# Merged weights and bias rows on TensorE, and per-head logarithms and exponentials on ScalarE, in a six-stage network kernel

### What is the reference?

```python
_, top_idx = jax.lax.top_k(sim, M)                     # M = 8
...
det = jnp.linalg.det(gram)
log_det = jnp.log(jnp.where(valid, det, 1.0) + 1e-06)
score = SIGN * log_det / float(s + 1) ** ALPHA
dot = jnp.einsum('cnd,d->cn', K, q_i) / HS ** 0.5
w = jax.nn.softmax(dot, axis=1)
out_s = jnp.einsum('cn,cnd->cd', w, V)
...
probs = jax.nn.softmax(scores / TEMP)
y_soft = probs @ outs
```

### What does the change do?

Memory attention: the products Wq Wk^T and Wv Wo are formed once at the start of the stage, so that the normalised tokens themselves serve as keys, and the product with the values gives the output at once; the key bias rides in an extra row (partition 96) that meets a row of ones. DPP attention on TensorE: two heads share one column block of the keys (6 blocks of 256 columns instead of 8, 7 units instead of 8), the biases of the token projections and of the output ride in an extra row, and one mask matmul covers two heads. DPP attention, VectorE to ScalarE: the determinants are scaled by the key's own norm inside the logarithm (`scale=` takes one column per head, so 12 instructions instead of one), the exponentials take their shift as a per-head `bias=`, the sum over the probabilities comes from `accum_out`, and four small copies move.

```diff
@@ memory attention, TensorE
-                    project(k_ps, wk).then_inc(k_ready, 1)
+                    for ho in range(2):
+                        for h in range(2):
+                            ins = nc.tensor.matmul(q_ps[0:HC + ho, ho, :], wqk[:, h, ho * HC:(ho + 1) * HC + ho],
+                                                   keys[0:HC, u, h, 0:T], start=h == 0, stop=h == 1)
...
-                    project(q_ps, wq).then_inc(q_ready, 1)
...
-                        for t in range(2):
-                            for h in range(2):
-                                ins = nc.tensor.matmul(y_ps[:, t * C:(t + 1) * C], oT[:, h, t * P:(t + 1) * P],
-                                                       wo[:, h, :], start=h == 0, stop=h == 1)
...
-                            nc.tensor.matmul(o_ps[:, h, :], v[:, u, j, h * HC:(h + 1) * HC], pT[:, j, :],
+                            nc.tensor.matmul(y_ps[:, t * C:(t + 1) * C], pT[:, j, at], v[:, u, j, :],
@@ DPP, TensorE
+                            nc.tensor.matmul(pair[:, :, nk - P:nk], ident_bf[:, :],
+                                             mask_bf[:, :].unsqueeze(1).broadcast_to([P, 2, P]), start=True,
+                                             stop=False, skip_group_check=True)
...
-                        nc.tensor.matmul(o, qkT[rows, u, j, t * P:(t + 1) * P], qkT[rows, u, 4 + j, 0:nk],
-                                         start=True, stop=False, skip_group_check=True)
-                        ins = nc.tensor.matmul(o[:, nk - P:nk], ident_bf[:, :], mask_bf[:, :], start=False,
-                                               stop=True, skip_group_check=True)
+                        ins = nc.tensor.matmul(o, qkT[rows, u, j, t * P:(t + 1) * P], qkT[rows, u, 4 + j // 2, 0:nk],
+                                               start=False, stop=j % 2 == 1, skip_group_check=True)
...
-                            ins = nc.tensor.matmul(part, ones_row[:, :], btok[:, c0:c1], start=False, stop=True)
+                                ins = nc.tensor.matmul(part, tT[0:HC + h, h, t * P:(t + 1) * P],
+                                                       wtok[0:HC + h, h, c0:c1], start=h == 0, stop=h == 1)
...
-        UNITS = {1: (0, 1, 2), 2: (3, 4, 5), 3: (6, 7)}
+        UNITS = {1: (0, 1, 2), 2: (3, 4), 3: (5, 6)}
@@ DPP, ScalarE
+                    nc.scalar.copy(det[:, :, 0, :], away[:, :, 0:SLOTS])
+                    nc.scalar.copy(veto[:, :, 0, :], gone[:, t, :, 0:SLOTS])
                     nc.scalar.activation(bent[:, :, :, :], bent[:, :, :, :], ACT.Square).then_inc(S["squared"], 1)
+
+                def extend(n, u, t):
+
+                    nc.scalar.copy(gone[:, t, :, SLOTS:], gone[:, t, :, 0:EXT - SLOTS])
+                    nc.scalar.copy(top[:, t, :, SLOTS:], top[:, t, :, 0:EXT - SLOTS]).then_inc(S["extended"], 1)
...
-                    nc.scalar.activation(ex[:, 0:2, :, :, :], ex[:, 0:2, :, :, :], ACT.Exp, scale=0.25)
+                    act.wait_ge(S["quarter_ready"], counted(n + 1))
+                    for h in range(H):
+                        nc.scalar.activation(per_head(ex[:, 0, :, :, :])[:, h, :], per_head(mx[:, :, :, :])[:, h, :],
+                                             ACT.Exp, bias=own_quarter[:, u, t, h:h + 1], scale=-0.25)
+                    nc.scalar.activation(ex[:, 1, :, :, :], ex[:, 1, :, :, :], ACT.Exp, scale=0.25)
...
-                    nc.scalar.activation(per_head(sc[:, :, :, :])[:, :, 0:VALID], per_head(det[:, :, :, :])[:, :, 0:VALID],
-                                         ACT.Ln, bias=consts["eps6"]).then_inc(S["log_ready"], 1)
+                    for h in range(H):
+                        ins = nc.scalar.activation(per_head(sc[:, :, :, :])[:, h, 0:VALID],
+                                                   per_head(det[:, :, :, :])[:, h, 0:VALID], ACT.Ln,
+                                                   bias=consts["eps6"], scale=feat[:, u, t, h, 2 * HS:2 * HS + 1])
...
-                    nc.scalar.activation(sc[:, :, :, :], sc[:, :, :, :], ACT.Exp).then_inc(S["probs_ready"], 1)
+                    nc.scalar.activation(hd[:, 4, :], hd[:, 0, :], ACT.Copy, scale=-1.0).then_inc(S["minus_ready"], 1)
+                    act.wait_ge(S["minus_ready"], counted(r + 1))
+                    for h in range(H):
+                        ins = nc.scalar.activation(per_head(sc[:, :, :, :])[:, h, :], per_head(sc[:, :, :, :])[:, h, :],
+                                                   ACT.Exp, bias=hd[:, 4, h:h + 1], accum_out=hd[:, 1, h:h + 1])
@@ DPP, VectorE
-                    send(nc.vector.tensor_copy(out[:, :, SLOTS:], out[:, :, 0:EXT - SLOTS]))
-                    link(nc.vector.tensor_copy(sim[:, :, SLOTS:], sim[:, :, 0:EXT - SLOTS]))
...
-                    send(nc.vector.tensor_copy(veto[:, :, 0, :], out[:, :, 0:SLOTS]))
-                    send(TT(det[:, :, 0, :], away[:, :, 0:SLOTS], over(mine, SLOTS), ALU.mult))
-                    send(TT(per_head(ex[:, 0, :, :, :]), over(self_sim, NCOMB), per_head(mx[:, :, :, :]), ALU.subtract))
...
-                    link(TT(per_head(det[:, :, 1:, :]), per_head(both[:, :, :, :]), over(mine, RD * SLOTS), ALU.mult))
...
-                    link(TT(scp, scp, over(hd[:, 0, :], NCOMB), ALU.subtract))
...
-                    send(nc.vector.tensor_reduce(hd[:, 1, :], per_head(sc[:, :, :, :]), AX.X, ALU.add))
```

More of the change, by code:

```diff
@@ L48, in send, with skip @@
         ins.then_inc(self.sem, 1)
+    def skip(self):
+        self.n += 1
+        self.eng.sem_inc(self.sem, 1)
     def close(self):
@@ L1022, in memory_attention_phase @@
         m = Mem(nc, ctx, "l3a")
-        wq = m.sb("wq", [HC, 2, C])
-        wk = m.sb("wk", [HC, 2, C])
-        wv = m.sb("wv", [HC, 2, C])
+        wqT = m.sb("wqT", [HC, 2, C])
+        wkT = m.sb("wkT", [HC, 2, C + 1])
+        wvT = m.sb("wvT", [HC, 2, C])
         wo = m.sb("wo", [HC, 2, C])
-        memT = m.sb("memT", [HC, 2, M])
         bq = m.sb("bq", [HC, 2])
-        bk = m.sb("bk", [HC, 2])
-        bv = m.sb("bv", [P, C])
+        bv = m.sb("bv", [HC, 2, P])
+        wqk = m.sb("wqk", [HC, 2, C + 1])
+        bqk = m.sb("bqk", [HC + 1, 2])
+        wvo = m.sb("wvo", [HC, 2, C])
+        bvo = m.sb("bvo", [P, C])
         bo = m.sb("bo", [P, C])
@@ L1036, in memory_attention_phase @@
         xn = m.sb("xn", [P, 2, 2, C])
-        tT = m.sb("tT", [HC, 2, 2, T])
-        qT = m.sb("qT", [HC, 2, 2, T])
-        kT = [m.sb(f"kT{k}", [HC, 2, T + M]) for k in range(2)]
+        keys = m.sb("keys", [HC + 1, 2, 2, T + M])
+        qT = m.sb("qT", [HC + 1, 2, 2, T])
         v = m.sb("v", [P, 2, 2, C])
@@ L1101, in _ @@
             def _(act):
-                for s in (xn_ready, tT_ready, qT_ready, kT_ready, probs_ready, oT_ready):
+                for s in (xn_ready, tT_ready, qT_ready, probs_ready):
                     act.sem_inc(s, 1)
                 rstd_steps_act(nc, act, moments_ready, half_log, moments, y0, consts["eps"])
-                act.wait_ge(weights_in, 9 * 16)
-                act.wait_ge(mem_ps, 1)
-                for k in range(2):
-                    for h in range(2):
-                        nc.scalar.activation(kT[k][:, h, T:T + M], k_ps[:, h, 0:M], ACT.Identity,
-                                             bias=bk[:, h:h + 1]).then_inc(mem_ready, 1)
+                act.wait_ge(folded, 1)
+                for h in range(2):
+                    nc.scalar.copy(wqk[:, h, :], s_ps[h][0:HC, 0:C + 1])
+                nc.scalar.copy(wvo[:, :, :], q_ps[0:HC, :, 0:C])
+                nc.scalar.copy(bqk[0:HC, 0:1], tp[0:HC, 0:1])
+                nc.scalar.copy(bqk[:, 1:2], tp[0:HC + 1, 1:2]).then_inc(folds_ready, 1)
+                act.wait_ge(folds_ready, 2)
                 act.wait_ge(rstd_ready, 1)
@@ L1123, in first @@
                     act.wait_ge(tp_ready, counted(n + 1))
[L1124 to L1128, removed]
+                    nc.scalar.copy(keys[0:HC, u, :, 0:T], tp_ps).then_inc(tT_ready, 1)
                     act.wait_ge(q_ready, counted(n + 1))
                     for h in range(2):
-                        ins = nc.scalar.activation(qT[:, u, h, :], q_ps[:, h, :], ACT.Identity, bias=bq[:, h:h + 1])
+                        ins = nc.scalar.activation(qT[0:HC + h, u, h, :], q_ps[0:HC + h, h, :], ACT.Identity,
+                                                   bias=bqk[0:HC + h, h:h + 1])
                     ins.then_inc(qT_ready, 1)
@@ L1142, in rest @@
                     nxt()
[L1144 to L1146 removed]
                 normal(0, 0)
[L1149 removed]
+                pipelined_late(act, first, rest, lambda n, u: None)
             @block.vector
             def _(dve):
+                nc.vector.memset(keys[HC:HC + 1, :, 1, :], 1.0).then_inc(ones_ready, 1)
                 moment_steps(nc, dve, stats, stats_ready, moments_ready, x_res, moments)
+                dve.wait_ge(folded, 1)
+                nc.vector.tensor_copy(bvo[:, :], v_ps[:, 0:C]).then_inc(folds_ready, 1)
```

(95 more changed lines are left out.)

155 lines of the change are left out of this document (77 added, 78 removed).

### What does the profiler show before the change?

The page is one execution under the profiler, slowest core; times in us unless marked ns, Lnnn a source line. Parts: engine busy times, 40 slices in busy tenths (PEclk is TensorE's granted clock), DMA queues, the critical chain, the costliest instruction groups (busy, mean ns, idle before and its releaser), DMA issues. The chain is left out here.

```text
span 7301.8 us, 140457 instructions
## 1 busy us (share of the span) xinstructions
PE 5434.8 (74%) x47540; PEld 4038.5 (55%) x47541; DVE 4836.3 (66%) x10669; ACT 2135.7 (29%) x5792; POOL 1467.3 (20%) x1237
## 2 busy tenths in 40 slices
PE   6777768878888888888888788752793597449990
PEld 2333337656666666666666566642583375449990
DVE  5777762279999999999999999972464333212223
ACT  3443332223323333333333333222220232223330
POOL 2233321100000000000000000004325200254446
PEclk8777779966666666666666666655896798569995
DMA  4000000011111111111111111111222101111113
GB/s 132 7 7 7 5 4 2 7 59 60 66 60 66 60 66 60 66 60 66 60 66 60 66 60 66 62 46 49 73 76 73 28 0 31 55 58 46 46 43 106
DMA packets 139797, 369.78 MB, mean 51 GB/s; under 512 B 29250, under 2 KB 94539, under 8 KB 113588
## 3 DMA queue, kind: packets, MB, share of 16 engines
q1 hardware_dynamic: 105428, 283.72, 11.3%
q0 software_dynamic: 33792, 78.69, 3.4%
HBM read 286.83 MB, written 75.50 MB: 50 GB/s over the span
## 5 line engine op out<-in xcount | busy, mean ns | idle before, releaser
L2653 PE MATMUL l2a_g<-l2a_feat,l2a_onehot 128*128 128x33 bf16 x27648 | 782.7, 184 | 327.7 <-DVE l2a_onehot L2528 202.2
L2653 PEld LDWEIGHTS l2a_g<-l2a_feat,l2a_onehot 128*128 128x128 bf16 x27648 | 762.5, 101 | 407.0 <-issue 346.3
L2600 PE MATMUL l2a_s<-l2a_qkT 32*128 32x128 f32 (+1 forms) x1536 | 621.1, 496 | 0.0
L2520 DVE TENSOR_REDUCE l2a_dots<-l2a_prod 128x144 f32<-128x2304 f32 x192 | 490.1, 2553 | 14.1 <-DVE l2a_det L2404 9.6
L1898 PE MATMUL l_y<-l_hc,l_selT 128*96 128x512 f32 x384 | 296.5, 866 | 265.3 <-POOL l_hc L1736 264.8
L2576 PE MATMUL l2a_a<-l2a_tT,l2a_wqk 96*96 96x256 f32 x1024 | 399.0, 574 | 21.5 <-ACT l2a_tT L2168 21.5
L2528 DVE TENSOR_SCALAR l2a_onehot<-l2a_spread,l2a_pos 128x4096 bf16<-128x4096 bf16 x288 | 360.7, 1280 | 43.2 <-DVE l2a_sc L2423 20.5
L1736 POOL TENSOR_TENSOR l_hc<-l_hs,l_bc 128x512 f32<-128x512 f32 x192 | 243.5, 1268 | 708.9 <-DVE l_hs L1803 707.7
L2625 PE MATMUL l2a_m<-main_ident,l2a_pv 128*96 128x128 f32 x2304 | 338.3, 319 | 57.8 <-DVEq L2461 57.8
L2289 POOL TENSOR_TENSOR l2a_rest_f<-l2a_feat 128x384 f32<-128x384 f32 x32 | 29.3, 915 | 1694.7 <-ACT l2a_feat L2181 1694.7
L2625 PEld LDWEIGHTS l2a_m<-main_ident,l2a_pv 128*96 128x96 f32 x2304 | 331.1, 201 | 64.3 <-issue 60.5
(11 more groups left out here) (411 smaller groups left out, 11623.5 us busy)
## 6 DMA issues: line engine op xcount, KB each, us to landing
l2a_spread<-l2a_idx_rows SPq DMA_DIRECT2D x192, 1024.0 KB, 4.7
rows_in<-main_zeros SPq DMA_DIRECT2D x1, 13824.0 KB, 59.7
l2f_xg<-rows_in SPq DMA_DIRECT2D x72, 192.0 KB, 2.4
rows_out<-l2f_ys POOLq DMA_DIRECT2D x72, 192.0 KB, 2.4
l3f_xg<-rows_in SPq DMA_DIRECT2D x72, 192.0 KB, 2.4
rows_out<-l3f_ys POOLq DMA_DIRECT2D x72, 192.0 KB, 2.4
l3f_w<-in_l3f_w SPq DMA_DIRECT2D x2, 4608.0 KB
l_xT<-in_l_xT SPq DMA_DIRECT2D x16, 384.0 KB, 3.8
```

Of the source, the lines that this page charges most:

```text
L2520: nc.vector.tensor_reduce(dots[:, quad_of(s[2]), 0:NPROD], prod[:, :, :, :], AX.X, ALU.add).then_inc(S["dots_ready"], 1)
L2600: nc.tensor.matmul(o, qkT[rows, u, j, t * P:(t + 1) * P], qkT[rows, u, 4 + j, 0:nk], start=True, stop=False, skip_group_check=True)
L2653: ins = nc.tensor.matmul(o[:, a * FEAT:a * FEAT + 2 * HS + 1], onehot[:, kt, at:at + P], feat3[:, s[1], kt, part, h, 0:2 * HS + 1], start= ...
```

### How long did it take before?

| | |
|---|---|
| median of three runs | 7300.88 us |
| profiled execution, its own time / its span | 7303.43 us / 7301.8 us |
| granted TensorE clock, mean over the span | 0.737 |
| busy: PE, PEld, DVE, ACT, POOL | 5434.8, 4038.5, 4836.3, 2135.7, 1467.3 us |
| L2390 DVE, self minus maximum, 128x480, x64 | 42.1 us |
| L2423 DVE, scores minus their maximum, 128x480, x64 | 42.1 us |
| small DVE operations L2387, L2384, L2380, L2381, half of L2443 | 16.5, 13.0, 11.6, 11.6, 11.7 us |

### Faster or slower?

Faster: a run takes 5.2% less time than it did.

The kernel takes 6924.13 us (median, 6920.44 to 6929.95) against 7308.02 us (7300.03 to 7312.34) before, measured side by side: the ratio is 0.9478 (95% interval 0.9468 to 0.9488), 384 us less. That is 51 us under the forecast of 6975 us and inside its range. The profiled execution took 6923.89 us with a span of 6922.3 us.

The account below looks back on a forecast made before the run. VectorE was taken to bound DPP attention and TensorE the memory attention: 7301 - 220 + 20 - 110 = 6991 us, and with a little from TensorE's shorter steps 6975 us, range 6890 to 7080.

Parts of the forecast that it names:

- VectorE's term: DPP attention: 270 us of VectorE operations go, counted as 220 us on the path because neighbouring records overlap.
- The term that was too small: DPP attention: TensorE's shorter steps return a little, taking the sum from 6991 to 6975 us; VectorE goes on binding.
- VectorE's net term: DPP attention: 220 us saved on VectorE less 20 us exposed on ScalarE, 200 us net.
- the price: DPP attention, VectorE: scaling of the determinants goes, 79.6 us with L2404, part of the 270 us.
- ScalarE's price: DPP attention: small activations and reads take 12 us instead of about 2 per half image, 640 us over 64, 20 exposed.
- The fear of the forecast: DPP attention: ScalarE, in order, holds back copies that release TensorE; all 640 us appear, 7611 us; chance of slower 0.03.
- Memory attention: Memory attention, TensorE-bound: removed projections 112 us, narrower values product about 15; counted 115 less 5 for folding weights, 110 us.

### Why was the prediction right, and where its sum was off?

The kernel went from 7308 to 6924 us, 384 us less (ratio 0.9478, 0.9468 to 0.9488), against a forecast of 6975 us.

**The main cause.** VectorE set the time of DPP attention, and its list got shorter: from the start of that stage to the start of the next it is busy for 2917 us instead of 3163, 246 us less, and idle for 228 us instead of 254, together 272 us. DPP attention gives 275 us of the 384 (with the memory attention alone put back the kernel took 7035 us), and memory attention the other 111 us. In DPP it takes both halves: the moves from VectorE to ScalarE alone give 142 us, the shorter TensorE list alone 62 us, both 275 us. With the moves alone VectorE lost 220 us of busy time, but was idle for 75 us more; in a window of 2940 us it waited 74 us for the output projection of TensorE, against 26 us before and 0.2 us with both.

**VectorE's term was right, with a condition that I had not seen.** The forecast took 220 us for the operations that leave VectorE, from 270 us of their busy time less the overlap of neighbours, and 20 us back for ScalarE, 200 us net. VectorE's busy time in the stage fell by 220 us with the moves alone, and by 214 us when they come on top of TensorE's half. In the kernel's time the moves are worth 211 us on top of everything else (7134.64 to 6924.13 us), but 142 us beside the old TensorE list. The forecast said that TensorE would not bind because it loses work too; it did not ask what would happen without that loss.

**The term that was too small is TensorE's.** The forecast gave its shorter steps in DPP "a little", 16 us. With the old VectorE list they returned 62 us (the kernel without the moves, 7134.64 us, less the 111 us of memory attention), and beside the shorter one 131 us (7054.74 to 6924.13 us). With the old list VectorE is idle for 28 us less and busy for 32 us less in the stage. The idle part is the wait for the output projection, 26 us in that window, which vanished. The busy part is mostly GpSimd by the trace: its squares, which start when the last projection unit is copied out, moved ahead of VectorE's weighting, and three of its operations fell from 702 to 546 ns, from 699 to 595 and from 385 to 173. From its base of 7301 us the forecast took 326 us; the change brought 384 us. The 58 us between are 46 us in this term, 11 us in VectorE's net term and 1 us in memory attention; each is known to about 12 us or worse, so only the first is clear of noise, and they divide so only if TensorE's half is put in first.

**The collision with GpSimd was inside the price.** The scaling of the determinants was priced at its mean of 1244 ns, which mixes 0.56 us in one half image and 1.98 us in the other, where a subtraction on GpSimd ran beside it. Moving only the start of that subtraction in the old kernel took the 1.98 us to 0.56 us and the kernel to 7267 us, 41 us less. So about 41 us of the 384 were waiting in the old kernel that a reordering alone removes. The Trainium skill says the same, in SBUF — State Buffer, Who interferes with whom: a VectorE instruction with two SBUF inputs contends with a GpSimd instruction that reads SBUF, and a reduction on this chip never does. The trace agrees on both: the product grew by 1.42 us, and a sum beside another GpSimd subtraction, one step later, kept its 2.55 us.

**ScalarE's price was a little too high, and its margin was not looked at.** Forecast were 12 us of small activations and reads for each half image, 640 us net over the stage, and 20 us exposed. Measured are about 10.3 us, because an exponential and the read of its sum take 0.31 us together and not 0.50; ScalarE's busy time in the stage rose by 560 us, and VectorE's waits for ScalarE are 9.8 us in the whole stage. The Trainium skill, ScalarE: Activation LUTs, What ACT_TABLE_LOAD costs, gives 186 ns + 0.833 ns for each column + 93 ns for each operand column; that is 312 ns for the exponential with a bias column and 402 ns for the logarithm with a scale and a bias column, and the trace has 314 and 406 ns. Yet with the logarithms done twice the kernel took 7049 us, 125 us more for 243 us of added work. ScalarE was busy for 918 of 1740 us, and still had little room where its results are awaited: with the added logarithms VectorE waited 54 us for them, and without them not at all in the same window. About a third of the loss is VectorE's weighting, which was pushed beside GpSimd's squares. The fear of the forecast (ScalarE holds back the copies for TensorE, all 640 us appear, 7611 us) did not come true; with the added logarithms a wait for the gather on TensorE does appear, 19.5 us.

**Memory attention** was forecast at 110 us net, from the rows of the key projection and the output projection that go; it is 111 us. TensorE is the busiest engine of the stage on both sides, and its busy time went with the removed matmuls: 415 us of 467 before, 307 of 357 after, 108 us less. (The 379 of 430 us on which the forecast rested reach 37 us past the end of the stage; without these it is 368 of 390 us.) The rows of TensorE give 114 us for the two projections that went, forecast as 112, and 18 us for the narrower product with the values, forecast as 15; the query and value projections that stay grew by 14 us.

**What stays open.** The 71 us that exist only with both halves are idle time of VectorE by the traces: 75 us more with the moves alone. Its waits for TensorE (48 us more in that window) and for the logarithms (21 us) account for most of it; how they divide was not tried by runs. Nor was it tried which of the three TensorE changes (key columns, bias rows, masks) is the one that VectorE needs. The granted TensorE clock over the stage rose from 0.67 to 0.70; how much of TensorE's shorter steps is this and how much the removed work, no run separates.

### What carries over to other kernels?

When work leaves the fullest engine, price it with the next engine's list as it will be, not as an average of busy shares: here the same move was worth 142 us beside the old TensorE list and 211 us beside the shorter one. Before an operation is moved because its mean is long, split the mean by step: one that is long only where GpSimd runs beside it can be shortened by moving a wait. An engine that is busy for half of the time may take one piece of work almost for nothing and let half of the next one show (here 125 of 243 us); so add the work a second time and measure, before more is moved there.

### What did the runs show of the hardware that was not expected?

A product on VectorE with both inputs in SBUF ended 0.42 us after a GpSimd subtraction that had started before it (1.98 us instead of 0.56 us), and a reduction beside another such subtraction kept its 2.55 us. An activation over 36 columns takes 406 ns with a scale and a bias column for each partition, 0.317 us of the engine's time when twelve follow one another, while one over 432 columns took 661 ns before: twelve times the instructions for the same elements cost 3.8 us instead of 0.66 us. An exponential over 40 columns with the read of its sum took 0.31 us of the engine's time in a row of twelve, though the two records read 314 and 187 ns; without the sum it took 0.23 us.
